# Sum of x and projection formed in PSUM by TensorE, first K and Q in the scores' banks, last MLP tile in halves

### What does this kernel compute?

```python
# first layer (_L0_cond_ref)
block_repr = inputs.reshape(B, n_blocks, block_size, H).sum(axis=2)
keys = jnp.einsum('bnh,kh->bnk', block_repr, Wk)
rms = jnp.sqrt(jnp.mean(keys * keys, axis=-1, keepdims=True) + EPS)
keys = keys / rms * rms_weight
scores = jnp.einsum('bnh,h->bn', keys, q)
attn = jax.nn.softmax(scores, axis=-1)
attended = jnp.einsum('bn,bnh->bh', attn, block_repr)
attended = jnp.broadcast_to(attended[:, None, :], (B, S, H))
proj = jnp.einsum('bsh,kh->bsk', attended, Wo)
x = inputs + proj
out = (x - mu) / jnp.sqrt(var + EPS) * ln_gamma + ln_beta
...
# second layer (_L1_cond_ref)
ada = (timestep_embed @ ada_w + ada_b)[:, None, :]
shift1, scale1, gate1, shift2, scale2, gate2 = jnp.split(ada, 6, axis=-1)
x1 = _ln(x) * (1.0 + scale1) + shift1
qkv = (x1 @ qkv_w + qkv_b).reshape(Bc, Tc, 3, H, DH)
attn = jnp.einsum('bthd,bshd->bhts', q, k) * scale
attn = jax.nn.softmax(attn, axis=-1)
attn_out = jnp.einsum('bhts,bshd->bthd', attn, v).reshape(Bc, Tc, INNER)
attn_out = attn_out @ out_w + out_b
x = x + gate1 * attn_out
x2 = _ln(x) * (1.0 + scale2) + shift2
h = jax.nn.gelu(x2 @ ffn_w1 + ffn_b1, approximate=False)
x = x + gate2 * (h @ ffn_w2 + ffn_b2)
...
x = x + _L0_cond_ref(x, ...)
x = x + _L1_cond_ref(x, ...)
```

### Which lines change?

The opening: TensorE multiplies each of batch 0's four tiles of x with the identity into a scores' bank and leaves the sum open (`base`). The projection is formed once, for four rows; ScalarE copies it out, and a product of a row of ones with batch 0's row is added to the four open banks. The wide copy of the attention, the projection for 128 partitions and VectorE's four sums are gone, and GpSimd adds beta to x ahead of the low parts of the first weights. ScalarE takes the projection's copy and the first shift row after the first quarter of Q's weights. K and Q of head 0 get two scores' banks, and their products are taken by part: those with a tile's high part first, those with its low part after. The last rows of shift, scale and gate go to other banks. The end: for the last unit of the MLP the residual times gate and the added residual are formed on VectorE while the first layer runs, so that two operations are left behind a product; its last tile is made in two halves of 256 columns, with its own stores.

```diff
@@ -246,7 +246,6 @@
         start.close()
         proj_rows = WkT[0:B, 0, :]
         pair_sums = prob[:, 1, 0:2 * D].rearrange("p (i d) -> p i d", i=2)
-        att_bc = prob[:, 1, 2 * D:2 * D + KT * P].rearrange("p (k t) -> p k t", k=KT)
         att, att_rows = [soft[:, at:at + KT * B].rearrange("p (k b) -> p k b", k=KT) for at in (64, 80)]
         V = sb("V", [P, 2, TT, 512], F32R)
         probT = sb("probT", [P, 3, TT, S], F32R)
@@ -270,12 +269,19 @@
         ps_m = ctx.enter_context(nc.psum_tensor("ps_m", [P, 4, 512], F32))
         pro = ps_m[:, 2, :]
         ada_rows = sums[0:B, :, :]
-        adaT = [pro[:, 288:320], ps_s[:, 2, 0:32]]
-        ada_bank = [ps_s[:, 3, :], ps_m[:, 0, :], ps_s[:, 0, :], ps_m[:, 1, :], ps_s[:, 1, :], ps_s[:, 3, :]]
+        adaT = [pro[:, 288:320], ps_m[:, BANK[("Q", 0)], 0:32]]
+        ada_bank = [ps_m[:, 0, :], ps_m[:, 3, :], ps_s[:, 0, :], ps_m[:, 0, :], ps_s[:, 1, :],
+                    ps_m[:, BANK[("K", 0)], :]]
         four = [ps_s[:, j, :] for j in range(4)]
 
         def f(ap):
             return ap.bitcast(F32)
+
+        def psum(tile):
+
+            if tile in (("K", 0), ("Q", 0)):
+                return ps_s[:, 2 + int(tile[0] == "Q"), :]
+            return ps_m[:, BANK[tile], :]
 
         def prob_tile(n, t):
 
...
@@ -487,12 +495,12 @@
             for b in range(B):
                 sp.dma_start(acc[:, tiles(b), :], rows(x, b)).then_inc(x_loaded[b], 16)
             sp.dma_start(Wo_sb[:, :, :], Wo.rearrange("(r p) h -> p r h", p=P)).then_inc(wo_loaded, 16)
+            sp.dma_start(wide[:, 1, :], bcast(beta, P)).then_inc(beta_loaded, 16)
             load_ada(0)
             sp.dma_start(wide[:, 0, :], bcast(gamma, P)).then_inc(gamma_loaded, 16)
             load_first(MK, qkv_v[MK][0])
             load_ada(1)
             load_first(MQ, qkv_v[MQ][0])
-            sp.dma_start(wide[:, 1, :], bcast(beta, P)).then_inc(beta_loaded, 16)
             for c in (3, 4):
                 load_ada(c)
             sp.wait_ge(wT_psum, KT)
@@ -602,6 +610,14 @@
 
             def store_out(b):
                 for j in range(TT):
+                    if b == B - 1 and j == TT - 1:
+                        for c in range(2):
+                            at = slice(256 * c, 256 * c + 256)
+                            sp.wait_ge(last_part, c + 1)
+                            for i in range(TT):
+                                sp.dma_start(turned_rows(out, b, i)[:, j, at],
+                                             acc[SQ * i:SQ * i + SQ, TT * b + j, at]).then_inc(out_stored, 16)
+                        break
                     sp.wait_ge(fin_done, TT * b + j + 1)
                     for i in range(TT):
                         sp.dma_start(turned_rows(out, b, i)[:, j, :],
...
@@ -726,9 +742,10 @@
                     pool.wait_ge(rstd_half, call + 1)
                     nc.gpsimd.tensor_tensor(shift[:, h], shift[:, h], rstd[:, h], ALU.mult).then_inc(shift_half, 1)
 
-            def first_beta(tiles_of_x):
-                for i in tiles_of_x:
-                    pool.wait_ge(z_sum, i + 1)
+            def first_beta():
+                pool.wait_ge(beta_loaded, 16)
+                pool.wait_ge(x_based, TT)
+                for i in range(TT):
                     nc.gpsimd.tensor_tensor(acc[:, i, :], acc[:, i, :], wide[:, 1, :], ALU.add).then_inc(xb_done, 1)
 
             def inverse_std(call):
@@ -785,13 +802,11 @@
             nc.gpsimd.tensor_scalar(small[:, 1:2], small[:, 0:1], 1.0 / D, EPS, ALU.mult, ALU.add).then_inc(keys_mean, 1)
             pool.wait_ge(keys_mean, 1)
             nc.gpsimd.tensor_tensor(small[:, 3:4], small[:, 1:2], minus_half[0:32, 0:1], ALU.pow).then_inc(keys_rms, 1)
+            first_beta()
             first_lows(MK, range(4))
+            half_inverse_std(0)
+            half_inverse_std(1)
             first_lows(MQ, range(1))
-            pool.wait_ge(beta_loaded, 16)
-            first_beta(range(2))
-            half_inverse_std(0)
-            first_beta(range(2, 4))
-            half_inverse_std(1)
             half_inverse_std(2)
             half_inverse_std(3)
             first_lows(MQ, range(1, 4))
@@ -937,17 +952,17 @@
 
             for mat in (MK, MQ):
                 act.wait_ge(first_loaded[mat], 16)
-                if mat == MQ:
-                    keep_ada(0)
                 for q in range(4):
+                    if mat == MQ and q == 1:
+                        act.wait_ge(proj_psum, 1)
+                        nc.scalar.copy(proj_rows, ps_m[0:B, 1, :]).then_inc(proj_sb, 1)
+                        keep_ada(0)
                     at = piece(mat, q)
                     src = at(first_raw[mat])
                     if mat == MQ:
                         nc.scalar.activation(src, src, ACT.Identity, scale=SCALE).then_inc(first_scaled, 1)
                         act.wait_ge(first_scaled, q + 1)
                     nc.scalar.copy(at(W[:, mat, HI]), src).then_inc(first_hi, 1)
-            act.wait_ge(proj_psum, 1)
-            nc.scalar.copy(proj_rows, ps_m[0:B, 1, :]).then_inc(proj_sb, 1)
             keep_ada(1)
             keep_ada(2)
 
...
@@ -1103,8 +1118,6 @@
             link(v.tensor_reduce(att, weighted[:, :, :].rearrange("p k (b n) -> p k b n", n=NBLK), axis=AX_X, op=ALU.add))
             link(v.reduce_sum(soft[:, 4:8], expd, axis=AX_X))
             link(v.reciprocal(soft[:, 8:12], soft[:, 4:8]))
-            v.tensor_scalar(att_bc, att[:, :, 0:1].to_broadcast([P, KT, P]), soft[:, 8:9], None,
-                            ALU.mult).then_inc(att_ready, 1)
             v.tensor_tensor(att_rows, att, soft[:, 8:12].unsqueeze(1).to_broadcast([P, KT, B]),
                             ALU.mult).then_inc(att_ready, 1)
 
@@ -1164,8 +1177,7 @@
                         dve.wait_ge(xx_done, TT * b + i + 1)
                     v.tensor_scalar(z, a, mean, inv, ALU.subtract, ALU.mult).then_inc(hat_done, 1)
 
-            def first_sum(i):
-                v.tensor_tensor(ps_s[:, i, :], acc[:, i, :], ps_m[:, 3, :], ALU.add).then_inc(z_sum, 1)
+            def first_moments(i):
                 dve.wait_ge(z_sum, i + 1)
                 half_moments(ps_s[:, i, :], i)
 
@@ -1183,16 +1195,14 @@
                 dve.wait_ge(x_new, i + 1)
                 half_moments(acc[:, i, :], i)
 
-            dve.wait_ge(proj_bc, 1)
             for i in range(2):
-                first_sum(i)
+                first_moments(i)
             dve.wait_ge(gamma_loaded, 16)
             dve.wait_ge(var_half, 1)
             for i in range(2):
                 centre(i)
-            dve.wait_ge(ada_rows_sb, 1)
             for i in range(2, TT):
-                first_sum(i)
+                first_moments(i)
             dve.wait_ge(rstd_half, 1)
             for i in range(2):
                 add_x(i)
...
@@ -1274,9 +1284,35 @@
                     dve.wait_ge(h_hi, at + 1)
                     v.tensor_tensor(hid(n)[:, LO, j, :], x4[:, j, :], f(hid(n)[:, HI, j, :]),
                                     ALU.subtract).then_inc(h_lo, 1)
+                    if n == B * JG - 1:
+                        a = acc[:, TT * (B - 1) + j, :]
+                        if j == 0:
+                            dve.wait_ge(wide_loaded[1], 16 * 4)
+                            dve.wait_ge(xx_loaded[1], 16 * 2)
+                        dve.wait_ge(m_free, AT[("Z", n - 2, j)] + 1)
+                        link(v.tensor_tensor(a, a, wide[:, 1, :], ALU.mult))
+                        link(v.tensor_tensor(a, a, xx_in[:, 1, j, :], ALU.add))
                 elif kind == "Z":
                     (jg, b), i = unit(n), tile[2]
                     a = acc[:, TT * b + i, :]
+                    if n == B * JG - 1:
+                        for c in range(2):
+                            if i == TT - 1 and c == 0:
+                                dve.wait_ge(first_half, 1)
+                                src = ps_s[:, 0, 0:256]
+                            else:
+                                dve.wait_ge(m_done, AT[tile] + 1)
+                                src = bank
+                            at = slice(256 * c, 256 * c + 256) if i == TT - 1 else slice(0, D)
+                            src = src[:, 0:256] if i == TT - 1 else src
+                            gated = prob[:, 1, D * i:D * i + D][:, at]
+                            v.tensor_tensor(gated, src, wide[:, 1, at], ALU.mult).then_inc(m_free, 1)
+                            dve.wait_ge(m_free, AT[tile] + 1 + int(i == TT - 1 and c))
+                            v.tensor_tensor(a[:, at], a[:, at], gated, ALU.add) \
+                                .then_inc(last_part if i == TT - 1 else fin_done, 1)
+                            if i < TT - 1:
+                                break
+                        continue
                     dve.wait_ge(m_done, AT[tile] + 1)
                     if n == 0 and i == 0:
                         dve.wait_ge(bias_loaded, 32)
@@ -1319,9 +1355,16 @@
```

(70 more changed lines are left out.)

### What did one profiled run look like?

The page is one execution under the profiler, slowest core; times in us unless marked ns, Lnnn a source line. Parts: engine busy times, 40 slices in busy tenths (PEclk is TensorE's granted clock), DMA queues, the critical chain, the costliest instruction groups (busy, mean ns, idle before and its releaser), DMA issues.

```text
span 1478.8 us, 18002 instructions
## 1 busy us (share of the span) xinstructions
PE 1458.7 (99%) x6431; PEld 1185.9 (80%) x6431; DVE 823.2 (56%) x1470; ACT 631.4 (43%) x1270; POOL 864.0 (58%) x897
## 2 busy tenths in 40 slices
PE   6999999999999999999999999999999999999998
PEld 3388888888888888888888888888888888888886
DVE  3687575646455464645546374678653276542225
ACT  2466565635435362534526253443744222422221
POOL 1799785867556286845527783663775556543300
PEclk8999999999999999999999999999999999999999
DMA  9576646568464555746365674738561514251002
GB/s 359 185 193 203 190 146 220 189 219 246 126 200 142 173 182 187 228 142 200 125 189 161 208 220 146 233 117 246 164 213 58 142 57 157 60 185 56 0 0 57
DMA packets 211373, 241.28 MB, mean 163 GB/s; under 512 B 11556, under 2 KB 142716, under 8 KB 208724
## 3 DMA queue, kind: packets, MB, share of 16 engines
q1 hardware_dynamic: 174168, 172.81, 37.6%
q10 hardware_dynamic: 37116, 67.33, 14.2%
HBM read 151.98 MB, written 88.10 MB: 162 GB/s over the span
## 4 chain that ended last, share of the span: by engine, by line
PE 93%; POOL 2%; ACT 1%; DVE 1%; DMA 1%; ACTq 0%; issue 0%; SPq 0%; DVEq 0%; POOLq 0%
PE ps_m L1393 68%; PE ps_s L1393 23%; POOL probT L811 1%; DMA acc<-in_x 1%; PE ps_s L1336 1%; PE ps_m L1401 1%; POOL prob L805 1%; PE ps_m L1336 0%; PE ps_m L1329 0%; ACT ps_m L985 0%; POOL acc L774 0%; POOL raw L768 0%; ACT xT L965 0%; ACTq L975 0%; PE ps_m L1355 0%
## 5 line engine op out<-in xcount | busy, mean ns | idle before, releaser
L811 POOL TENSOR_TENSOR probT<-probT 128x512 fp32r<-128x512 f32 x256 | 324.0, 1297 | 304.9 <-ACT probT L1039 304.4
L1393 PE MATMUL ps_m<-xT,W 128*128 128x512 f32 x1536 | 359.0, 389 | 1.2 <-DVE xT L1216 1.2
L1393 PEld LDWEIGHTS ps_m<-xT,W 128*128 128x128 f32 x1536 | 288.3, 188 | 62.2 <-DVE xT L1216 2.6
L967 ACT ACTIVATE QK<-ps_m,cols 128x512 fp32r<-128x512 f32 x128 | 87.9, 693 | 267.8 <-PE ps_m L1393 267.7
L1019 ACT ACTIVATE prob<-ps_s,neg_max 128x512 f32<-128x512 f32 x256 | 172.5, 688 | 42.1 <-DVE neg_max L1260 31.9
L1393 PE MATMUL ps_s<-QK 128*128 128x512 f32 x768 | 185.5, 390 | 0.4 <-DVE QK L1218 0.4
L1393 PE MATMUL ps_m<-probT,V 128*128 128x512 f32 x768 | 184.8, 389 | 0.0
L1270 DVE STREAM_TRANSPOSE prob<-prob 128x512 f32<-128x512 f32 x256 | 166.2, 687 | 25.6 <-POOL prob L805 24.7
L1218 DVE SCALAR_TENSOR_TENSOR QK<-ps_m,cols,QK 128x512 fp32r<-128x512 f32 x128 | 95.5, 747 | 149.8 <-ACT QK L967 149.7
L805 POOL TENSOR_SCALAR prob<-prob,row_inv 128x512 f32<-128x512 f32 x256 | 173.9, 697 | 8.5 <-DVE row_inv L1265 7.7
L1393 PE MATMUL ps_m<-W,O 128*128 128x512 f32 x768 | 177.9, 390 | 0.0
(11 more groups left out here) (151 smaller groups left out, 1371.5 us busy)
## 6 DMA issues: line engine op xcount, KB each, us to landing
p_mid<-prob SPq DMA_DIRECT2D x256, 256.0 KB, 5.8
probT<-p_mid ACTq DMA_DIRECT2D x256, 256.0 KB, 4.2
xT<-xT_mid SPq DMA_DIRECT2D x48, 512.0 KB, 7.1
raw<-in_L_cond_qkv_w SPq DMA_DIRECT2D x12, 1024.0 KB, 7.7
xT_mid<-xT SPq DMA_DIRECT2D x4, 2048.0 KB, 10.1
raw_w<-in_L_cond_ffn_w SPq DMA_DIRECT2D x8, 1024.0 KB, 8.2
raw<-in_L_cond_ffn_w SPq DMA_DIRECT2D x7, 1024.0 KB, 5.3
acc<-in_x SPq DMA_DIRECT2D x4, 1024.0 KB, 11.9
```

The lines of the kernel that those rows point to most:

```text
L811: nc.gpsimd.tensor_tensor(low, f(low), f(probT[:, HI, j, :]), ALU.subtract).then_inc(c_lo, 1)
L967: nc.scalar.activation(dst, bank, ACT.Identity, bias=bias).then_inc(hi_done, 1)
L1393: last = mm(out_ap, stationary(a, k), moving(c, k), start=(k == 0 and n == 0), stop=(k == last_k - 1 and n == len(PAIRS) - 1))
```

### How long did it take before?

| quantity | value |
|---|---|
| median of 3 runs | 1480.65 us (1480.44 to 1481.66) |
| profiled execution, its own time | 1480.57 us |
| span of that execution in the trace | 1478.8 us |
| TensorE busy in the span | 1458.7 us (99%) |
| VectorE, ScalarE, GpSimd busy | 823.2, 631.4, 864.0 us |
| mean granted clock of TensorE | 0.996 |
| chain that ended last, TensorE's share | 93% |
| TensorE busy in the first 60 us | 46.5 us |
| mean weight load of the split products | 188 ns |

### Faster or slower?

Run time went up by 0.83%.

| | before | changed |
|---|---|---|
| median, us | 1480.61 (1480.44 to 1481.66, 4 runs) | 1494.16 (1492.92 to 1494.43, 4 runs) |
| ratio to before, 95% interval | | 1.0083 (1.0071 to 1.0096) |
| profiled execution, its own time, us | 1480.57 | 1492.92 |
| its span, us | 1478.8 | 1491.2 |
| TensorE busy in the span, us | 1458.7 | 1469.3 |

The medians lie 13.5 us apart, the ratio puts the changed kernel 0.83% above the kernel before (0.71 to 0.96%), and the span grew by 12.4 us. TensorE follows a fixed list, so the start of the same step in both traces shows where the time went. Times are in us from the start of the span.

What follows compares the result with a forecast made beforehand. TensorE, busy 99% of the span, was taken as the bound. Terms summed to -2 us without the clock, -5 with it, some lost to waits for Q's weights: 1477.2 us, range 1473.6 to 1481.4.

Steps and rivals of the forecast that it cites:

- The products with the identity would fill idle time: Opening: two fp32 identity products in TensorE's idle time, two before the last block sums; -3 us if clock holds, about one half.
- The prediction's way to the other side: Clock falls anyway, two later identity products at half clock push keys back 3 us, split tile costs 1 us more: 1482.2 us.
- The projection would start 0.7 us sooner: Opening: the attention's wide copy (1.02 us) leaves, so the projection starts about 0.7 us sooner: -0.7 us.
- TensorE's work stays the same: Opening: one projection of four matmuls leaves and four one-row products come, so TensorE's sum stays.
- K and Q of head 0 would start at the first high part: Before head 0's scores: K and Q start at the first rounded part, losing stalls, ending near 65.0 instead of 66.31: -1.3 us.
- The last tile nets about 0: Kernel end: VectorE's chain shortens by 1.3 us, but 24 narrow matmuls take 3 to 4.5 us instead of 2.9; net about 0.

### Why was the prediction wrong?

The prediction was 1477.2 us, faster than 1480.65; the kernel took 1494.16, slower by 13.5 and outside the range. The main cause is the place of GpSimd's four adds of beta. They now run just when VectorE has to form the score tile (32x128 elements that TensorE needs to spread the scores); VectorE stood 4.35 us in an operation that took 0.33 before, TensorE stood idle with it, and its clock fell to 0.50. With these adds alone moved behind the low parts of K's first weights, the kernel took 1483.3 us, 1.0014 of the kernel before (1.0003 to 1.0026) where the whole change is at 1.0083: most of the loss is gone. With everything of the change but the sum in PSUM and its order, the kernel took 1481.8 us, 1.0007 of before (0.9998 to 1.0016): K and Q by part and the last tile in halves carry none of it that can be told.

Step by step:

- **The products with the identity would fill idle time at 0.9 us each and might hold the clock; one half for 3 us gained.** Wrong in size, and partly by chance. The 0.9 us came from products at full clock, but TensorE was at half clock there: two products took 3.76 us, and the keys began 4.7 us later. The clock did rise before the keys, which took 3.62 us instead of 6.37, so that 2.0 us of loss stayed. The prediction's way to the other side, 1482.2 us (its own terms add up to 1482.6), had these products push the keys back by 3 us, and is the closest it came. In the trace of the kernel with 128-row products, where the clock rose earlier, the transposes behind the keys began at 28.23, as before (28.25): there the same products cost nothing and gained nothing. The kernel without them was measured only with the rest of the sum left out too, so their price by themselves is not shown.
- **The projection would start 0.7 us sooner.** This step failed, and with it the forecast. The sum looked at TensorE's work and left out that the diff moves four GpSimd adds of 1.23 us in front of VectorE's chain. TensorE waited 4.35 us for the score tile (0.33 before), the clock fell to 0.50 in that gap, and the three products for shift and scale behind it took 5.17 us instead of 2.74. The projection began 8.3 us later, not 0.7 sooner; 2.0 of these were lost before this point, 4.0 are the wait, 2.3 the clock. The 0.7 were not to be had either: TensorE waited only 0.24 us for the projection's input before, and with the adds moved back the projection began 3.04 us after the score product instead of 3.28. That VectorE does not wait for a late result of GpSimd is shown by giving the score operation to ScalarE: it took 0.40 us in the middle of the adds, on the same signal; VectorE's next two operations, which read PSUM, took their usual 0.19 us each, and it then stood 6.99 us in the first one that reads two SBUF tiles. So only some forms of operation are held up, and by GpSimd's running instructions. The Trainium skill, "SBUF — State Buffer", section "Who interferes with whom", has the rule: VectorE and GpSimd share one pair of ports as an exclusive lock, taken by some forms of VectorE operation, and "PE and ACT never wait on anyone". The traces agree on who waits. By the page the waiting engine blocks until the other's instruction ends; here VectorE waited through four in a row, and once through eight, and on this the measurement decides. In the kernel before it got in after a single one.
- **TensorE's work stays the same, since one-row products replace a projection.** True of the work (four products of two records each), not of the time: the clock fell a second time near 49.3 us with TensorE busy throughout, and 1.2 us in these products and 2.15 in the shift and scale products behind them were lost, 3.3 in all. With products of 128 rows for the same sum the two groups took 3.70 and 7.03 us instead of 4.89 and 9.18, and the kernel 1486.3 us. With the adds of beta moved back and twelve more one-row products the clock was at 0.50 for 20.5 us while TensorE was never idle, and the kernel took 1501.8 us. With the adds of beta moved back and nothing else, the same four products ran at 1.00 throughout, so a few of them need not cost anything. Each kernel was profiled once, so a part of chance in the second fall is not excluded. The Trainium skill, "TensorE: Matmul & The Clock Gate", section "What's actually happening", says that the gate is set "based on how busy the PE has been recently"; in these traces a TensorE that the profile shows as busy without a gap did not keep its clock, and on this the measurement decides.
- **K and Q of head 0 would start at the first high part, 1.3 us gained.** Only about 0.5 came: from the start of these products to the next step took 5.68 us (71.67 to 77.35) instead of 6.17 (60.08 to 66.25), by fewer stalls. The start did not move: the products still begin right behind the first low part (it ends at 71.62, they start at 71.67). The diff gives them new banks, but the general wait that belongs to their old banks, `pe.wait_ge(m_free, NEED[tile])`, stands ahead of them and asks for just that low part. It can be read in the code, and that it set the start is argued from these two times; taking it out was not tried.
- **The last tile nets about 0.** Close: from the start of the last four tiles to the end 17.05 us instead of 16.62. The 24 narrow products took 3.0 us (1482.31 to 1485.35) where a tile takes 2.7, VectorE's tail fell from 2.14 to 0.88 us, and the stores took it back: 4.9 us from VectorE's end to the end of the span instead of 3.4, with eight small stores issued one after the other in 3.67 us where four were enough.

What stays open: the 0.9 us lost between the scores of head 0 and the last tiles, of which longer waits for low parts of Q and K explain some 0.5 (1.0 us instead of 0.45 in all; one is 0.58 us where it was 0.28); and when the clock rises for the first time, at about 25.5 us in the changed kernel's trace and at about 13.2 with the 128-row products, with the same work ahead of it. Between these two traces it moved the keys by 2.0 us. Executions of one program lie up to 8 us apart here (with the score operation reading one column again and again instead of a tile, from 1487.1 to 1495.1 us); how much of that comes from the clock is not shown, as only one execution of each kernel was profiled.

### What carries over to other kernels?

A change that takes work off one engine has to be read for what it moves on the others: look at which GpSimd operations now run beside a short VectorE operation on the critical path, above all where several stand in a row. In an opening where the engine's clock is not yet settled, price an added product by a row of the same stretch at the same clock, not by one from later on. And when a tile moves to another bank, look for the waits that still belong to the old one.

### What did the runs show of the hardware that was not expected?

- VectorE's `tensor_scalar` on 32x128 elements took 4.35 us beside four GpSimd adds in a row (0.33 alone), and a `tensor_tensor` on 128x128 took 6.99 us beside eight (0.29 alone). A `tensor_reduce` that started 0.05 us ahead of the first add took its usual 0.67. Two operations that read PSUM took 0.19 us each in the middle of the adds. Reading one column again and again instead of a tile did not free the `tensor_scalar`.
- VectorE does not always wait for the whole row. In the kernel before, beside the four GpSimd operations that make the low parts of K's weights (32.74 to 37.86 us, with a wait for a signal written ahead of each), its operation on 128x512 took 1.02 us and ended at 34.29, just behind the first of them. Beside the same four, run straight behind the adds, it got in only at the end of the last. What decides between the two is open.
- TensorE, busy without a gap, was at a granted clock of 0.50 for 20.5 us: 17.4 us of one-row products and 3.0 us of the products of 128 rows and four columns behind them, in which the clock came back.
- The clock column read 1.00 ahead of its first recorded change while the records ran at half speed (0.94 us for an fp32 record of 512 columns in the changed kernel's trace, 0.45 once the clock was up).
